# Router scores computed as 64 more columns of z, and the last output share and the gated z cut into smaller pieces

## The chip, the cores and the metric

One Trainium2 chip, 8 cores. Each core takes 128 of the 1024 query rows (2 batches of 512) and runs the whole network on them, without talking to the others. The metric is the device time of the slowest core, in microseconds (us).

## What is computed

The reference is four blocks, each added to x. The last block is what the change touches, with the output product of the block before it.

```python
x = x + _L0_xattn_ref(_layernorm(x), ctx, ...)      # fake-quantised x @ ctx
x = x + _L0_ffn_ref(_layernorm(x), ...)             # base product + LoRA experts, top 2 of 8
x = x + _L1_xattn_ref(_layernorm(x), ctx, mask, ...)  # 32 heads, 8 key/value heads, softmax, out @ o_proj_w.T
x = x + _L1_ffn_ref(_layernorm(x), A_w, B_w, Wq_w, keys)

def _L1_ffn_ref(x, A_w, B_w, Wq_w, keys):
    q = jnp.einsum('bsd,rd->bsr', x, Wq_w)            # 1024 -> 16
    scores = jnp.einsum('bsr,er->bse', q, keys)       # 16 -> 64 experts
    top_vals, top_idx = jax.lax.top_k(scores, 16)
    gate = one_hot(top_idx) * softmax(top_vals)       # summed over the 16 places
    z = jnp.einsum('bsd,nd->bsn', x, A_w)             # 1024 -> 512 = 64 experts x 8
    return jnp.einsum('bsn,on->bso', z * gate, B_w) * SCALING
```

## The kernel before

Five queues (TensorE, VectorE, ScalarE, GpSimd, and SyncE for all DMAs) run programs written out by hand, in an order that tables of numbers set; semaphores tie them together. Every weight and activation is split into a high and a low fp16 part; `product` computes each block as three matmuls (high x high, high x low, low x high). ScalarE makes the high part (`high`), VectorE the low part (`low`), and a weight arrives in pieces through a ring of five staging buffers.

The program has three stretches. In the **unit passes** (index u, 0 to 34) TensorE makes V, K and Q tiles of 24 matmuls each; `turn_unit` transposes the normalised unit before it, and `between(u)` slips in work of the first blocks. In the **tile passes** (t, 0 to 31) each t is one attention head: `score(t+3)`, `turn(t)` (8 transposes of the softmaxed tile), then `weigh` (probabilities by V) or `share` (a group of 4 heads by its output weights O0 to O7, added into x in two halves of 512 columns). The **end** is what follows t = 31, and the change is mostly there:

- `weigh_half(1)`, then the last group's share: for each half of its heads, both column halves n. Between them a product with one column (`w_mean`) gives the row mean of what the share will add, so that VectorE can centre x and write h = (x - centre) * rstd early and add the share to h by columns (L961). Each of these adds is followed by four transposes (L1065) of one half of h, which ScalarE and VectorE split into `ht`.
- `rq_pass` (L1296): 24 matmuls of 128 columns give the 16 router values transposed. ScalarE copies them (`rq`), and one fp32 matmul with `keys` (L1320) gives the 64 scores.
- `z_pass` (L1303): z in two halves of 256 columns, 24 matmuls each.
- VectorE: three Newton steps for 1/std of the last layernorm (`gain`), twice `max` and `match_replace` for the top 16, with ScalarE's exp between; then `gate_z` (L1018) multiplies z by the gates, half by half.
- `turn_z` (L1327) transposes the gated half; ScalarE and VectorE split it into `zt`; `y_half` multiplies by B; VectorE adds each of three column pieces into x (L1039) and SyncE sends it out.

A and B weights lie where keys and values of attention lay (`k_mem`, `v_mem`), so their pieces are split once enough scores are done.

## Time and profile before

| | us |
|---|---|
| runs: median (lowest to highest) | 466.6 (422.96 to 503.52) |
| profiled execution, its own time | 423.09 |
| its span, first to last instruction, slowest core (7) | 421.3 |
| spans of the eight cores | 420.4 to 421.3 |
| TensorE busy / VectorE / ScalarE / GpSimd | 414.5 / 354.0 / 272.5 / 1.3 |

The three runs shown are 503.52, 466.6 and 422.96. The profiled execution is within 0.03% of the lowest. TensorE's granted clock is full (2.4 GHz) through it, on every core 0.998 or more of it. All times below are of core 7 of this execution, counted from the span's start. A matmul's duration in a timeline row reaches from issue to the end of its write; the rate is the distance between starts (a merged row of n matmuls lasts n distances and some 0.16 us).

### The profile page before, as it was taken

The page shows a single profiled execution, that of the slowest core. Times are in us where ns is not written, and L with a number is a line of the kernel's source. Part 1 is how long each engine was busy: PE and PEld are TensorE (multiplying, and loading weights), DVE is VectorE, ACT ScalarE, POOL GpSimd, SP SyncE. Part 2 cuts the span into 40 slices and gives each one's busy share as a digit, 9 for nine tenths or more (in the row PEclk, how much of TensorE's full clock was granted, in tenths as well). Part 3 has the DMA queues.
Part 4 walks back from the last instruction along what each step waited for, and adds up shares of the span by engine and source line. Part 5 has one row for each costly group of instructions (what it writes and reads, how often), then busy time and mean ns, then how long its engine had stood idle before and what let it go on. Part 6 is the DMA issues. An engine that isn't in the chain of part 4 may idle for free.

```text
span 421.3 us, 6169 instructions; the slowest of 8 cores (420.4 to 421.3 us)
## 1 busy us (share of the span) xinstructions
PE 414.5 (98%) x2203; PEld 218.0 (52%) x2203; DVE 354.0 (84%) x781; ACT 272.5 (65%) x541; POOL 1.3 (0%) x10
## 2 busy tenths in 40 slices
PE   8999999999999999999999999999999999999996
PEld 3444444454455545555545555555555555556664
DVE  1779986982589999799995989999989999999764
ACT  2749664233256654666645868999989898899230
POOL 1000000000000000000000000000000000000000
PEclk9999999999999999999999999999999999999999
DMA  7899998471836777586772341274546575664001
GB/s 131 267 302 266 262 251 242 107 174 50 186 84 171 193 188 193 89 188 188 170 178 33 100 101 51 66 177 109 142 116 134 154 203 143 167 174 120 2 1 50
DMA packets 18782, 62.36 MB, mean 148 GB/s; under 512 B 2368, under 2 KB 2752, under 8 KB 18752
## 3 DMA queue, kind: packets, MB, share of 16 engines
q1 hardware_dynamic: 18752, 61.98, 57.3%
q8 instruction: 17, 0.28, 0.3%
q14 instruction: 13, 0.11, 0.1%
HBM read 61.45 MB, written 0.52 MB: 147 GB/s over the span
## 4 chain that ended last, share of the span: by engine, by line
PE 95%; DMA 2%; DVE 1%; ACT 0%; issue 0%; SPq 0%; DVEq 0%
PE psum L1096 49%; PE psum L1051 14%; PE psum L1173 10%; PE psum L1202 9%; PE psum L1188 7%; PE psum L1107 2%; DMA v_mem<-in_ctx_t 2%; PE psum L1215 1%; PE psum L1127 1%; PE psum L1065 1%; PE psum L1303 0%; PE psum L1296 0%; DVE h L961 0%; DVE c_mem L834 0%; PE psum L1327 0%
## 5 line engine op out<-in xcount | busy, mean ns | idle before, releaser
L1096 PE MATMUL psum<-w_mem,c_mem 128*128 128x512 f16 x768 | 169.7, 379 | 1.0 <-DVE w_mem L839 0.6
L1096 PEld LDWEIGHTS psum<-w_mem,c_mem 128*128 128x128 f16 x768 | 75.0, 98 | 88.7 <-DVE w_mem L839 1.1
L653 DVE SCALAR_TENSOR_TENSOR w_mem<-stage,w_mem 128x1024 f16<-128x1024 f32 x84 | 100.3, 1219 | 1.1 <-ACT w_mem L477 0.2
L480 ACT ACTIVATE w_mem<-stage 128x1024 f16<-128x1024 f32 x80 | 82.1, 1069 | 2.0 <-DMA stage<-in_wblk 1.1
L527 ACT ACTIVATE junk<-psum 128x128 bf16<-128x128 f32 x96 | 25.4, 281 | 51.2 <-PE psum L1096 51.2
L1173 PE MATMUL psum<-k_mem,q_mem 128*128 128x512 f16 x192 | 46.7, 379 | 0.0
L1051 PE MATMUL psum<-w_mem,h_mem 128*128 128x512 f16 x192 | 44.1, 379 | 0.0
L616 ACT ACTIVATE c_mem<-psum 128x512 f16<-128x512 f32 x64 | 34.8, 598 | 13.2 <-PE psum L1188 13.1
L1096 PE MATMUL psum<-w_mem,ht 128*128 128x512 f16 x192 | 42.9, 379 | 0.0
L859 DVE CUSTOM_DVE_ANT_0 w_mem<-psum,maskt 128x1024 f32<-128x1024 f32 x32 | 38.9, 1217 | 3.6 <-issue 3.3
L922 DVE TENSOR_TENSOR c_mem<-psum,c_mem 128x512 f16<-128x512 f32 x64 | 41.1, 684 | 0.4 <-ACT c_mem L616 0.4
L566 ACT ACTIVATE w_mem<-w_mem,stat 128x1024 f32<-128x1024 f32 x32 | 37.0, 1158 | 2.5 <-DVE stat L859 2.4
L1202 PE MATMUL psum<-c_mem,v_mem 128*128 128x512 f16 x168 | 38.5, 379 | 0.0
L518 ACT ACTIVATE v_mem<-psum 128x512 f16<-128x512 f32 x16 | 9.5, 594 | 39.5 <-PE psum L1096 39.5
L1188 PE MATMUL psum<-ident,w_mem 128*128 128x128 f32 x256 | 33.2, 273 | 0.0
L1188 PEld LDWEIGHTS psum<-ident,w_mem 128*128 128x128 f32 x256 | 29.9, 140 | 6.3 <-issue 0.2
L1096 PEld LDWEIGHTS psum<-w_mem,ht 128*128 128x128 f16 x192 | 18.8, 98 | 21.1
L1173 PEld LDWEIGHTS psum<-k_mem,q_mem 128*128 128x128 f16 x192 | 18.7, 98 | 21.1 <-DVE q_mem L716 0.5
L579 ACT ACTIVATE w_mem<-w_mem,stat 128x1024 f32<-128x1024 f32 x25 | 28.9, 1156 | 0.0
L1051 PEld LDWEIGHTS psum<-w_mem,h_mem 128*128 128x128 f16 x192 | 18.6, 98 | 19.3 <-DVE h_mem L877 0.2
L1202 PEld LDWEIGHTS psum<-c_mem,v_mem 128*128 128x128 f16 x168 | 16.4, 98 | 16.7
L724 DVE SCALAR_TENSOR_TENSOR v_mem<-psum,v_mem 128x512 f16<-128x512 f32 x16 | 11.0, 687 | 15.8 <-ACT v_mem L518 15.8
(164 smaller groups left out, 396.9 us busy)
## 6 DMA issues: line engine op xcount, KB each, us to landing
stage<-in_wblk SPq DMA_DIRECT2D x92, 512.0 KB, 5.4
k_mem<-in_ctx_kn SPq DMA_DIRECT2D x8, 512.0 KB, 7.3
v_mem<-in_ctx_t SPq DMA_DIRECT2D x5, 512.0 KB, 6.7
stage<-in_wblk SPq DMA_DIRECT2D x8, 256.0 KB, 8.8
v_mem<-in_ctx_t SPq DMA_DIRECT2D x6, 256.0 KB, 8.7
stage<-in_wra SPq DMA_DIRECT2D x1, 544.0 KB, 8.5
xa<-in_x SPq DMA_DIRECT2D x1, 512.0 KB, 6.9
stage<-in_lora_b SPq DMA_DIRECT2D x1, 512.0 KB, 8.3
```

Of the source, the lines that this page charges most:

```text
L480: nc.scalar.activation(parts(q, 0), staged(q), ACT.Copy, scale=WSC).then_inc(w_hi, 1)
L566: nc.scalar.activation(prob[r], prob[r], ACT.Exp, bias=stat[:, 0, r:r + 1], scale=-1.0, accum_out=stat[:, 1, r:r + 1]).then_inc(exped, 1)
L579: nc.scalar.activation(prob[r], prob[r], ACT.Copy, scale=stat[:, 2, r:r + 1]).then_inc(normed[0], 1)
L616: nc.scalar.activation(pt[g % 2][0][:, 4 * c:4 * c + 4, i * P:(i + 1) * P], turn_bank[c].rearrange("p (k n) -> p k n", k=4), ACT.Copy).the ...
L653: nc.vector.scalar_tensor_tensor(parts(q, 1), staged(q), WSC, parts(q, 0), ALU.mult, ALU.subtract)\
L859: nc.vector.tensor_tensor_reduce(out=prob[r].rearrange("p (n w) -> p n w", n=2), in0=psum[:, score_bank(t):score_bank(t) + 2, :], in1=mask ...
L922: nc.vector.tensor_tensor(part[1], turn_bank[c].rearrange("p (k n) -> p k n", k=4), part[0], ALU.subtract).then_inc(p_lo, 1)
L1051: ins = nc.tensor.matmul(dst, left[k][l], right[k][r], start=(first and k == 0 and (l, r) == PASSES[0]), stop=(last and k == n - 1 and (l, ...
L1096: ins = nc.tensor.matmul(bank[u % UNIT_BANKS], left, w[r][:, k, :], start=(k == 0 and (l, r) == PASSES[0]), stop=(k == KC - 1 and (l, r) = ...
L1173: ins = nc.tensor.matmul(bank[score_bank(t) + n], qt[l][:, t, :], kt[r][:, g, n * W512:(n + 1) * W512], start=((l, r) == PASSES[0]), stop= ...
L1188: ins = nc.tensor.transpose(turn_bank[c][:, j * P:(j + 1) * P], prob[t % RING_E][:, k * P:(k + 1) * P], ident[:, :])
L1202: ins = nc.tensor.matmul(value_bank(g), v[l][:, g // HG, k, g % HG * P:(g % HG + 1) * P], pt[g % 2][r][:, k, :], start=(k == 0 and (l, r) ...
```

## The change

1. **A merged router weight.** The 16-wide router weight and the keys are multiplied once, on TensorE, during the unit passes: GpSimd clears the left half of h (free between its third use and the end), SyncE loads `keys` eight times along its diagonal, TensorE transposes `wq` after unit 26 and multiplies it with this block-diagonal matrix in one fp32 call of 512 columns after unit 27. ScalarE and VectorE split the result into `m_s`. After score 15 GpSimd copies both parts beside the A weights, which now lie with a row of 576 columns (64 + 512). The score of tile 0 waits for `mix_lo`, the last piece of A for score 19.
2. **Scores as columns of z.** `rq_pass`, its copy and the keys matmul are gone from the end; z's first half has 320 columns, 64 of them the scores. VectorE takes the maxima from PSUM; the exp's bias is made by ScalarE.
3. **The last share in column pieces** of 512, 256 and 256, the first with the mean product between its head halves; the transposes of h stand between the pieces, each piece is added to h and right behind to x, and z's passes go by halves of the contraction.
4. **Gated z in parts** of 128, 128 and 256 columns, each with its own gate, transposes, split and product with B.

```diff
+        wa_s = [k_mem[:, 2 * l * BLK:2 * l * BLK + KC * WIDE].rearrange("p (k n) -> p k n", k=KC) for l in range(2)]
...
+        GATED = (range(0, 1), range(1, 2), range(2, BC))
+        zt_bank = [bank[5], bank[6], bank[7]]
+        z_half = [z_bank[0][:, NX:NX + BOT // 2], z_bank[1][:, BOT // 2:BOT]]
+        mix_bank, sco = bank[6], z_bank[0][:, 0:NX]
...
+        H_PIECES = ((0, slice(0, W512)), (1, slice(0, W512 // 2)), (1, slice(W512 // 2, W512)))
+
+        def last_share(n, cols):
+
+            return (bank[5] if cols.start else share_bank[n])[:, cols]
...
                         sp.dma_start(maskt[:, :], mask).then_inc(mask_in, 16)
                         sp.dma_start(wq[:, :], wqr).then_inc(router_in, 16)
-                        sp.dma_start(keys[:, :], keys_t).then_inc(router_in, 16)
+                        sp.wait_ge(mix_clear, 1)
+                        for k in range(KC):
+                            sp.dma_start(h[k * RD:(k + 1) * RD, k * NX:(k + 1) * NX], keys_t).then_inc(router_in, 16)
...
+                pool.wait_ge(h_turned, 4)
+                nc.gpsimd.memset(h[:, 0:KC * NX], 0.0).then_inc(mix_clear, 1)
+                pool.wait_ge(mix_lo, 1)
+                pool.wait_ge(scored, TILES // 2)
+                for l in range(2):
+                    nc.gpsimd.tensor_copy(wa_s[l][:, :, 0:NX], m_s[l][:, :].rearrange("p (k n) -> p k n", k=KC))\
+                        .then_inc(mix_moved, 1)
...
+                    if (item, c) == (A_ITEM, PIECES - 1):
+                        act.wait_ge(scored, 5 * HG)
...
+                    if u == MIX_WITH - 1:
+                        act.wait_ge(wq_turned, 1)
+                        nc.scalar.activation(hg[:, :], mix_bank[:, 0:KC * RD], ACT.Copy).then_inc(wq_copied, 1)
+                    if u == MIX_WITH:
+                        act.wait_ge(mix_done, 1)
+                        nc.scalar.activation(m_s[0][:, :], mix_bank, ACT.Copy, scale=WSC).then_inc(mix_hi, 1)
...
-                    if t == ROUTER_WITH:
-                        act.wait_ge(router_in, 32)
-                        nc.scalar.activation(wq_s[0][:, :], wq[:, :], ACT.Copy, scale=WSC).then_inc(wq_hi, 1)
...
+                square_sum(0)
+                last_high(0)
+                square_sum(1)
+                square_sum(2)
+                last_high(1)
                 act.wait_ge(exp2_ask, 1)
-                nc.scalar.activation(ex2, sco, ACT.Exp, scale=st[:, 19:20], bias=sc2[:, 0:1]).then_inc(exp2_done, 1)
-                for half in range(2):
-                    act.wait_ge(z_turned, half + 1)
-                    nc.scalar.activation(zt_half(0, half), zt_turned(half), ACT.Copy).then_inc(z_hi, 1)
+                nc.scalar.activation(sc2[:, 0:1], m16[:, 0, 0:1], ACT.Copy, scale=rs[:, 0:1]).then_inc(exp2_biased, 1)
+                act.wait_ge(exp2_biased, 1)
+                act.wait_ge(exp2_ask, 2)
...
+                        nc.vector.scalar_tensor_tensor(m_s[1][:, :], mix_bank, WSC, m_s[0][:, :],
+                                                       ALU.mult, ALU.subtract).then_inc(mix_lo, 1)
...
+                def h_add(i):
+                    dve.wait_ge(share_done, 2 * (NG - 1) + i + 1)
+                    n, cols = H_PIECES[i]
+                    nc.vector.scalar_tensor_tensor(h_piece(i), last_share(n, cols), first_w, h_piece(i), ALU.mult, ALU.add)\
+                        .then_inc(h_done, 1)
+
+                def last_add(i):
+                    n, cols = H_PIECES[i]
+                    nc.vector.scalar_tensor_tensor(x_half(n)[:, cols], last_share(n, cols), IWSC, x_half(n)[:, cols],
+                                                   ALU.mult, ALU.add).then_inc(last_used, 1)
+
+                def last_low(c):
+                    dve.wait_ge(h_hi, 5 + c)
+                    nc.vector.tensor_tensor(ht[1][:, 4 * c:4 * c + 4, :], h4_bank[c].rearrange("p (k n) -> p k n", k=4),
+                                            ht[0][:, 4 * c:4 * c + 4, :], ALU.subtract).then_inc(h_lo, 1)
+
+                var, half_y, gain_w = st[:, 14:15], st[:, 13:14], st[:, 16:17]
+                root = Links(dve, root_links)
+
+                h_add(0)
+                last_add(0)
+                h_add(1)
+                last_add(1)
+                last_low(0)
+                h_add(2)
+                last_add(2)
                 dve.wait_ge(sq_summed, 2)
-                var, half_y = st[:, 14:15], st[:, 13:14]
-                root = Links(dve, root_links)
                 root(nc.vector.tensor_tensor(var, sq_sum[:, 0:1], sq_sum[:, 1:2], ALU.add))
                 root(nc.vector.tensor_scalar(var, var, 1.0 / D, first_eps, ALU.mult, ALU.add))
+                dve.wait_ge(sq_summed, 3)
+                root(nc.vector.scalar_tensor_tensor(var, sq_sum[:, 2:3], 1.0 / D, var, ALU.mult, ALU.add))
...
+                last_low(1)
+                root_step()
+                root.wait()
                 root_square()
                 root_scale()
                 root_step()
                 root.wait()
                 root_square()
-                dve.wait_ge(sc_done, 1)
-                link.mark(nc.vector.tensor_copy(sco, rq_bank[:, 256:256 + NX]))
-                root_scale()
-                chain_wait()
-                link.mark(nc.vector.max(m16[:, 0, :], sco))
-                root_step()
-                chain_wait()
-                link.mark(nc.vector.match_replace(rep2a, m16[:, 0, :], sco, -BIG))
-                root.wait()
-                root_square()
-                chain_wait()
-                link.mark(nc.vector.max(m16[:, 1, :], rep2a))
                 root_scale()
                 root_step()
                 root.wait()
-                nc.vector.tensor_scalar(sc2[:, 0:1], m16[:, 0, 0:1], -1.0, gain, ALU.mult, ALU.mult).then_inc(exp2_ask, 1)
+                root.mark(nc.vector.tensor_scalar(gain_w, gain, IWSC, None, ALU.mult))
+                root(nc.vector.tensor_scalar(rs[:, 0:1], gain, -IWSC, None, ALU.mult))
+                dve.wait_ge(z_done, 1)
+                dve.sem_inc(gate, 1)
+                link.mark(nc.vector.max(m16[:, 0, :], sco))
+                link.wait()
+                dve.sem_inc(exp2_ask, 1)
+                link.mark(nc.vector.match_replace(rep2a, m16[:, 0, :], sco, -BIG))
...
                 gate_z(0)
-                share_add(NG - 1, 0)
+                gate_z(1)
                 gated_low(0)
-                gate_z(1)
-                share_add(NG - 1, 1)
                 gated_low(1)
+                gate_z(2)
+                link(nc.vector.scalar_tensor_tensor(rep2a, rep2b, -BIG, ex2, ALU.is_equal, ALU.mult, accum_out=sc2[:, 1:2]))
+                gated_low(2)
...
+                        pe.wait_ge(router_in, 16 * (KC + 1))
+                        pe.wait_ge(h_lo, 4)
+                        nc.tensor.transpose(mix_bank[:, 0:KC * RD], wq[:, :], ident[:, :]).then_inc(wq_turned, 1)
+                    if u == MIX_WITH:
+                        pe.wait_ge(wq_copied, 1)
+                        nc.tensor.matmul(mix_bank, hg[:, :], h[:, 0:KC * NX], start=True, stop=True).then_inc(mix_done, 1)
...
+                        pe.wait_ge(mix_lo, 1)
...
+                def last_piece(i):
+                    n, cols = H_PIECES[i]
+                    product(last_share(n, cols), *last_parts(range(HG), n, cols)).then_inc(share_done, 1)
+
+                def last_turn(c, chunks):
                     for k in chunks:
-                        ins = nc.tensor.matmul(rq_bank[0:RD, 0:P], wq_v[l][:, k, :], ht[r][:, k, :],
-                                               start=(k == 0 and (l, r) == (0, 0)), stop=(k == KC - 1 and (l, r) == (0, 1)))
-                    return ins
+                        ins = nc.tensor.transpose(h4_bank[c][:, k % 4 * P:(k % 4 + 1) * P], h[:, k * P:(k + 1) * P], ident[:, :])
+                    if k % 4 == 3:
+                        ins.then_inc(h_turned, 1)
...
+                product(share_bank[0], *last_parts(range(HG // 2), 0, whole), last=False)
+                pe.wait_ge(o_lo, NG + 1)
+                pe.wait_ge(mean_lo, 1)
+                product(mean_bank, [[x[:, i * P:(i + 1) * P] for x in ot[(NG - 1) % 2]] for i in range(HG)],
+                        [[x[:, i:i + 1] for x in w_mean] for i in range(HG)]).then_inc(mean_done, 1)
+                product(share_bank[0], *last_parts(range(HG // 2, HG), 0, whole), first=False).then_inc(share_done, 1)
+                pe.wait_ge(share_used, added(NG - 2, 1))
+                last_piece(1)
+                pe.wait_ge(h_done, 4)
+                last_turn(0, range(4))
+                last_piece(2)
+                pe.wait_ge(h_done, 5)
+                last_turn(1, range(4, 6))
...
-                for c in range(2):
-                    pe.wait_ge(h_hi, 5 + c)
-                    for l in range(2):
-                        rq_pass(l, 0, range(4 * c, 4 * c + 4))
-                    z_pass(0, 0, 0, range(4 * c, 4 * c + 4))
-                for c in range(2):
-                    pe.wait_ge(h_lo, 5 + c)
-                    ins = rq_pass(0, 1, range(4 * c, 4 * c + 4))
-                ins.then_inc(rq_done, 1)
-                z_pass(0, 0, 1, range(3 * KC // 4))
-                pe.wait_ge(rq_copied, 1)
-                nc.tensor.matmul(rq_bank[:, 256:256 + NX], rq[:, :], keys[:, :], start=True, stop=True).then_inc(sc_done, 1)
-                z_pass(0, 0, 1, range(3 * KC // 4, KC))
-                z_pass(0, 1, 0).then_inc(z_done, 1)
...
+                pe.wait_ge(mix_moved, 2)
+                halves = range(KC // 2), range(KC // 2, KC)
+                pe.wait_ge(h_hi, 5)
+                z_pass(0, 0, 0, halves[0])
+                pe.wait_ge(h_done, 6)
+                last_turn(1, range(6, 8))
+                z_pass(0, 0, 1, halves[0])
+                pe.wait_ge(h_lo, 5)
+                z_pass(0, 1, 0, halves[0])
+                pe.wait_ge(h_hi, 6)
+                z_pass(0, 0, 0, halves[1])
+                z_pass(0, 0, 1, halves[1])
+                pe.wait_ge(h_lo, 6)
+                z_pass(0, 1, 0, halves[1]).then_inc(z_done, 1)
...
                 z_pass(1, 0, 0)
                 z_pass(1, 0, 1)
                 turn_z(0)
+                turn_z(1)
                 z_pass(1, 1, 0).then_inc(z_done, 1)
                 split_wait(pe, "B")
-                y_half(0, 0)
-                turn_z(1)
-                for n, cols in LAST_PIECES[1:]:
-                    y_half(n, 0, cols)
-
                 for n, cols in LAST_PIECES:
-                    y_half(n, 1, cols).then_inc(y_done, 1)
+                    y_part(n, cols, 0)
+                    y_part(n, cols, 1)
+                    if n == 0:
+                        turn_z(2)
+                for n, cols in LAST_PIECES:
+                    y_part(n, cols, 2).then_inc(y_done, 1)
```

On TensorE the unit passes, rows of before (w_mem and c_mem are weights and context, ht the normalised x, ident,h_mem the transposes of a unit):

```order
L1096 MATMUL psum<-w_mem,c_mem 128x512 x24
L1107 MATMUL psum<-ident,h_mem 128x128 x4
L1096 MATMUL psum<-w_mem,ht 128x512 x24
L1107 MATMUL psum<-ident,h_mem 128x128 x4
L1096 MATMUL psum<-w_mem,c_mem 128x512 x24
```

The same place now, with the transpose of wq and the product of the merged weight:

```order
L1164 MATMUL psum<-w_mem,c_mem 128x512 x24
L1175 MATMUL psum<-ident,h_mem 128x128 x4
L1228 MATMUL psum<-ident,wq 128x128
L1164 MATMUL psum<-w_mem,ht 128x512 x24
L1175 MATMUL psum<-ident,h_mem 128x128 x4
L1231 MATMUL psum<-h,hg 128x512
L1164 MATMUL psum<-w_mem,c_mem 128x512 x24
```

Two instructions came in; nothing left this place. TensorE at the end, before, from the last share on (h_mem is the attention output, k_mem the A weights, v_mem the B weights, c_mem the gated z):

```order
L1051 MATMUL psum<-w_mem,h_mem 128x512 x12
L1051 MATMUL psum<-w_mean,h_mem 128x1 x12
L1051 MATMUL psum<-w_mem,h_mem 128x512 x12
L1065 MATMUL psum<-ident,h 128x128 x8
L1296 MATMUL psum<-ht,wq_s 16x128 x8
L1303 MATMUL psum<-k_mem,ht 128x256 x4
...
L1320 MATMUL psum<-keys,rq 128x64
L1303 MATMUL psum<-k_mem,ht 128x256 x26
L1327 MATMUL psum<-ident,c_mem 128x128 x2
```

And now:

```order
L1119 MATMUL psum<-w_mem,h_mem 128x512 x6
L1119 MATMUL psum<-w_mean,h_mem 128x1 x12
L1119 MATMUL psum<-w_mem,h_mem 128x512 x6
L1119 MATMUL psum<-w_mem,h_mem 128x256 x12
L1361 MATMUL psum<-ident,h 128x128 x4
L1119 MATMUL psum<-w_mem,h_mem 128x256 x12
L1361 MATMUL psum<-ident,h 128x128 x2
L1389 MATMUL psum<-k_mem,ht 128x320 x4
L1361 MATMUL psum<-ident,h 128x128 x2
L1389 MATMUL psum<-k_mem,ht 128x320 x20
L1389 MATMUL psum<-k_mem,ht 128x256 x16
L1414 MATMUL psum<-ident,c_mem 128x128 x2
```

The mean product moved ahead by six matmuls, the transposes of h went between pieces, and the 24 router matmuls and the keys call are gone, for 24 matmuls of z with 320 columns in place of 256. On VectorE the end, before, around the first maxima (st holds the Newton steps):

```order
L978 TENSOR_TENSOR st<-st 128x1
L997 MAX m<-c_mem 128x8
L982 SCALAR_TENSOR_TENSOR st<-st 128x1
L1000 MATCH_REPLACE c_mem<-m,c_mem 128x64
L974 SCALAR_TENSOR_TENSOR st<-st 128x1
L1004 MAX m<-c_mem 128x8
```

And now:

```order
L1048 SCALAR_TENSOR_TENSOR st<-st 128x1
L1067 TENSOR_SCALAR st<-st 128x1
L1068 TENSOR_SCALAR rs<-st 128x1
L1071 MAX m<-psum 128x8
L1074 MATCH_REPLACE c_mem<-m,psum 128x64
L1077 MAX m<-c_mem 128x8
```

The Newton steps (on st) stood between the search's instructions and now stand ahead of it, seven of them behind the second low part of ht.

## Rows read from the trace of the kernel before

**Rows 1.** The page, busy time of each engine.
```profile
PE 414.5 (98%) x2203; PEld 218.0 (52%) x2203; DVE 354.0 (84%) x781; ACT 272.5 (65%) x541; POOL 1.3 (0%) x10
```

**Rows 2.** Busy time by stretch: PE, PEld, DVE, ACT, POOL, clock, DMA.
```profile
170.00:182.00 12.00, 12.00 (x62) 5.97 (x60) 10.46 (x30) 7.91 (x29) 0.00 (x0) 1.00 0.46 113
...
300.00:310.00 10.00, 10.00 (x56) 5.58 (x55) 9.96 (x18) 9.92 (x16) 0.00 (x0) 1.00 0.58 157
```

**Rows 3.** Timeline of TensorE, the end: start, duration, instruction.
```profile
396.41 2.75 PE L1051 MATMUL psum<-w_mem,h_mem 128*128 128x512 f16 x12
399.00 0.45 PE L1051 MATMUL psum<-w_mean,h_mem 128*128 128x1 f16 x12
399.30 2.75 PE L1051 MATMUL psum<-w_mem,h_mem 128*128 128x512 f16 x12
401.89 0.60 PE L1065 MATMUL psum<-ident,h 128*128 128x128 f32 x4
402.90 0.66 PE L1065 MATMUL psum<-ident,h 128*128 128x128 f32 x4 [0.41 <-DVE h L961]
403.48 0.61 PE L1296 MATMUL psum<-ht,wq_s 128*16 128x128 f16 x8
...
406.96 0.43 PE L1320 MATMUL psum<-keys,rq 16*128 16x64 f32 x2
407.32 3.01 PE L1303 MATMUL psum<-k_mem,ht 128*128 128x256 f16 x26
410.67 0.44 PE L1327 MATMUL psum<-ident,c_mem 128*128 128x128 f32 x2 [0.34 <-DVE c_mem L1018]
...
413.64 4.08 PE L1051 MATMUL psum<-v_mem,c_mem 128*128 128x256 f16 x30
```

**Rows 4.** Timeline of VectorE, the end.
```profile
399.91 0.16 DVE L957 SCALAR_TENSOR_TENSOR st<-psum,st 128x1 f32<-128x1 f32 x1 [1.20 <-PE psum L1051]
...
400.95 0.75 DVE L961 SCALAR_TENSOR_TENSOR h<-psum,st,h 128x512 f32<-128x512 f32 x1
...
406.28 0.16 DVE L974 SCALAR_TENSOR_TENSOR st<-st 128x1 f32<-128x1 f32 x1
406.48 0.16 DVE L978 TENSOR_TENSOR st<-st 128x1 f32<-128x1 f32 x1
...
407.80 0.23 DVE L997 MAX8 m<-c_mem 128x8 f32<-128x64 f32 x1
...
410.19 0.42 DVE L1018 SCALAR_TENSOR_TENSOR c_mem<-psum,c_mem 128x256 f32<-128x256 f32 x1
```

**Rows 5.** Timeline of ScalarE, the end.
```profile
402.53 0.60 ACT L499 ACTIVATE ht<-psum 128x512 f16<-128x512 f32 x1 [5.54 <-PE psum L1065]
```

**Rows 6.** Instructions on the tile keys: durations min, median, max.
```profile
L1320 PE MATMUL psum<-keys,rq x2: 270/294/318, 407.0 to 407.1; 16*128 16x64 f32 x2
```

**Rows 7.** Timeline of TensorE in the unit passes.
```profile
101.48 0.27 PE L1142 MATMUL psum<-ident,hg 128*128 128x128 f32 x1
101.59 0.59 PE L1051 MATMUL psum<-w_mem,ht 128*128 128x512 f16 x2
...
186.26 0.60 PE L1107 MATMUL psum<-ident,h_mem 128*128 128x128 f32 x4
```

**Rows 8.** Timeline of VectorE in the unit passes.
```profile
184.32 0.69 DVE L734 TENSOR_TENSOR h_mem<-psum,ss 128x512 f32<-128x512 f32 x1
```

**Rows 9.** Timeline of SyncE's queue after K1's first piece.
```profile
155.25 0.43 SPq L450 DMA_DIRECT2D keys<-in_keys_t  x1
158.63 1.46 SPq L408 DMA_DIRECT2D stage<-in_wblk  x2
```

**Rows 10.** Timeline of GpSimd, the start.
```profile
1.49 0.29 POOL L465 TENSOR_SCALAR_AFFINE_SELECT ident<-ident 128x128 f32<-128x128 f32 x1 [0.23 <-POOL off L462]
```

**Rows 11.** Timeline of VectorE, then TensorE, in tile pass 13.
```profile
303.06 1.28 DVE L922 TENSOR_TENSOR c_mem<-psum,c_mem 128x512 f16<-128x512 f32 x2
305.80 0.38 PE L1188 MATMUL psum<-ident,w_mem 128*128 128x128 f32 x2
```

More of the change, by code:

```diff
@@ new lines, in turn_z, with y_part @@
+                def turn_z(i):
+                    pe.wait_ge(zg_done, i + 1)
+                    pe.wait_ge(last_used, 3)
+                    for j, k in enumerate(GATED[i]):
+                        ins = nc.tensor.transpose(zt_bank[i][:, j * P:(j + 1) * P], zg[:, k * P:(k + 1) * P], ident[:, :])
+                    ins.then_inc(z_turned, 1)
+                def y_part(n, cols, i):
+                    pe.wait_ge(z_lo, i + 1)
+                    return product(y_piece(n, cols), [[x[:, k, :] for x in zt] for k in GATED[i]],
+                                   [[x[:, k, n * W512 + cols.start:n * W512 + cols.stop] for x in wb] for k in GATED[i]],
+                                   first=i == 0, last=i == len(GATED) - 1)
```

176 lines of the change are left out of this document (85 added, 91 removed).

## The prediction

> **What bounds the kernel now.** I read the page's busy times first: TensorE has work for 414.5 of 421.3 us, VectorE for 354.0 [rows 1]. Then the stretches: in the unit passes and in the tile passes TensorE's row is full, 12.00 of 12 and 10.00 of 10 us, at full clock [rows 2]. So until about 396 us an instruction added to TensorE costs its whole length, and one added elsewhere costs nothing while its engine keeps its lead. In the same rows VectorE has 10.46 of 12 and 9.96 of 10, so the leads are small and have to be checked one by one. Last the timeline of the end [rows 3 to 5]: there TensorE and a chain of small VectorE instructions take turns, and nearly every wait of TensorE for VectorE is found there. The last matmul ends at 413.64 + 4.08 = 417.72.
>
> Rates, from distances between starts in [rows 3]: 512 columns (396.41 to 399.00) / 12 = 0.216 us; 256 columns (3.01 - 0.16) / 26 = 0.109; so 320 columns 0.135. A transpose of 128 fp32 columns costs 0.11 (101.48 to 101.59) [rows 7].
>
> **Part 1, the merged weight in the unit passes.** TensorE gets one transpose, 0.11, and one fp32 product of 512 columns. No such product stands in the trace. The transposes carry fp32 at 0.11 per 128 columns, and the keys call shows that one fp32 call is two matmuls [rows 6]: 2 x 4 x 0.109 = 0.87. From below, one pass at the fp16 rate, 0.22. From above, the keys call itself, 64 columns from 406.96 to 407.32 [rows 3], times eight: 2.9. The keys call is short and its time may be mostly its weight loads, so I take the value built on the transposes, of whose shape (128 partitions) the product is. Added: 0.11 + 0.87 = 1.0 us, bounds 0.33 and 3.0. It is all on the path, since TensorE is full there.
>
> Cover for the rest. ScalarE copies 128 and 512 columns more, VectorE makes one low part of 512 columns (0.69, as L734 [rows 8]). VectorE finishes the normalised unit at 184.32 + 0.69 = 185.01, TensorE turns it at 186.26 [rows 7, 8]: a lead of 1.25 us, and the next unit's turn on TensorE itself comes 1.0 later. So the 0.69, and a wait for ScalarE's copy of some tenths, stay hidden. If the cover were gone it would cost at most 0.7. In the tile passes one copy of ScalarE and one of VectorE go; TensorE does not wait for them, so nothing is gained.
>
> SyncE gets a wait for GpSimd's clearing and seven more issues. The clearing waits for the transposes behind unit 17; SyncE comes there some five unit passes later, at 155 [rows 9], so the wait is over by then, and only weight loads are queued behind it. One issue holds the queue 0.43, with gaps 0.47; seven are 3.3 us, and the queue idled from 155.68 until 158.63 [rows 9]. The next weight load starts some 0.4 late; five staging buffers ahead of use, that is nothing. GpSimd's two copies into A's rows, behind score 15, are waited for only at the end, 90 us on.
>
> **Part 2, the end.** I walk the new order with these rates, from 396.41.
> - Share half (6 x 0.216) to 397.70, mean product 0.30 as between 399.00 and 399.30. VectorE took up the mean 0.91 after that product's first issue (399.00, 399.91) [rows 3, 4]: now at 398.61. From there to the first add into h it took 1.04 (400.95 - 399.91): 399.65, where the share's first piece is just done (six more matmuls, 399.30, and 0.16). The add ends at 400.40.
> - Meanwhile TensorE does the second piece, 12 x 0.109, to 400.61. Then four transposes (0.44), the third piece (1.31), two transposes: 402.57. Before, TensorE finished its share at 401.89, then transposed four, stood from 402.33 to 402.90, and transposed four again [rows 3]. The stand is gone, since a piece of product covers each add; the second-half columns are added by VectorE in two instructions instead of one, some 0.15 more on an engine that has time here.
> - z's first half: 24 x 0.135 = 3.24. Before, from 403.48 to the end of its 24th matmul at 407.32 + 10 x 0.109 = 408.41, that is 4.93: 24 router matmuls (1.65), the keys call (0.36) and 24 x 0.109. With the last two transposes and a wait of a tenth for the last add, the first half is done at **406.1** instead of 408.4. The splits of ht lie inside it: after the transposes ScalarE needs 0.60 [rows 5] and its squares 0.6 each; I get the second high part at 404.3 where TensorE wants it at 404.5, and the second low part at 405.2 where it wants it at 405.6. That cover is thin, a few tenths.
> - The scores are then in PSUM at 406.3. But VectorE is not ready: behind the second low part (from 404.5, 0.6) stand seven Newton instructions at 0.195 (406.28 to 406.48 [rows 4]), 1.4, and two scalings, 0.4: the first MAX is at 406.85. From MAX to gate it was 410.19 - 407.80 = 2.39 with five Newton instructions between. Without them and with a shorter second maximum chain 1.6 to 2.39; I take 1.6, since each of the instructions that leave is a tenth or more. The gate of 128 columns takes 0.28 (0.42 for 256). First gated part at **408.75**; before, 410.61, and TensorE began to transpose at 410.67.
> - TensorE has done the first two passes of z's second half at 407.87 (16 x 0.109) and stands 0.9 us. The new bound is the small-operand chain, not TensorE.
> - From the first gated transpose on, TensorE took 417.72 - 410.67 = 7.05 before. Now: two transposes some 0.35, z's third pass 0.87, y 12 x 0.216 + 24 x 0.109 = 5.2, transposes 0.22, end 0.16: 6.8. Each split of a part is covered by the pass or by the first products of y.
> Last matmul at 415.55, 2.15 us earlier. The final adds and DMAs are the same.
>
> **Sum.** Against the profiled execution's own 423.09 (span 421.3, 1.8 around it): 423.09 - 2.15 + 1.0 = **421.9 us**. The median shown, 466.6, is of three runs of which two lie far above the profiled one; the forecast is for executions like the lowest (422.96), and a comparison of medians of unlike runs says nothing on it.
>
> **Bounds.** If the product costs 0.33: 421.3. If VectorE's chain were no bound at all (gate ready at 407.87): 0.9 less, 421.0. If MAX to gate stays 2.39: 422.7.
>
> **Rival 1, the fp32 product is dear, and the kernel gets slower.** One mechanism in one place, behind unit 27, where TensorE is full. By the keys call's rate it costs 2.9 + 0.11; then 423.09 - 2.15 + 3.0 = 423.9. It decides from 2.15 us on. For it: it is the only true fp32 product in the trace, and its two matmuls start 0.16 apart for 64 columns. Against: each had a weight load of its own length beside it, which does not grow with columns. Chance 0.12.
>
> **Rival 2, the thin covers in the end don't hold.** TensorE waits for ht's parts or for an add of h, and the search begins later: three places with a few tenths of slack, ScalarE now having five instructions in a row there. Half of the 2.15 is lost: 423.0. For it: before, every one of these hand-overs cost 0.3 to 0.4. Against: each is placed behind 0.5 to 1.3 us of matmuls. Chance 0.22.
>
> **Rival 3, GpSimd holds up VectorE.** Its copies fall in tile pass 12 or 13, where VectorE is 99.6% busy [rows 2]. VectorE's low parts of a tile, 303.06 + 1.28 = 304.34, are waited for by the transposes at 305.80 [rows 11], a lead of 1.4 us. A GpSimd instruction took 0.29 for 128 columns [rows 10], so at most 1.2 for 512, 2.4 for both. If VectorE stands for all of it, TensorE stands 1.0: 422.9. For: no row shows the two at work together. Against: between 301.9 and 304.3 VectorE mostly reads PSUM. Chance 0.06. The Trainium skill, "SBUF — State Buffer", section "SBUF: two separate sides", has it that VectorE with two SBUF inputs and GpSimd reading SBUF take one port pair in turn, each for a whole instruction; by that rule the low parts of weights are the instructions that would stand, and no row of before shows it.
>
> **Rival 4, the change gains more:** the search is quicker than I take it and the product cheap, 421.2. Chance 0.10. The forecast, within 0.5 of 421.9, has 0.50.
>
> **Range and chances.** 421.0 to 424.0 holds the forecast, its bounds and all rivals' values; spread between executions (0.13 between the lowest and the profiled one) widens it to **420.8 to 424.1**. A measurement of this kernel tells about 2% (8 us) from no change, and no case comes near that. Faster by over 2%: 0.01. Slower: 0.02, for a stall in the tile passes that repeats, which nothing shows. Within: 0.97.
>
> **What the profile after would show.** Right: two fp32 matmuls behind unit 27, together near 0.9 us, and every later unit and tile about 1.0 late; the mean product about 1.3 after its old place minus that shift, that is 397.7 + 1.0; no wait of TensorE between the transposes of h; first half of z done 2.3 earlier in relation; a stand of about 0.9 before the first gated transpose, released by the gate; 6.8 from there. Wrong: a distance of over 2 us behind unit 27; waits of TensorE for ht; MAX later than 0.6 behind z's first half; any wait of TensorE between 165 and 395 us.

## The result, and the profile after

The changed kernel takes **422.02 us** (median of 14 runs), the kernel before 423.21 (median of 14). The ratio is 0.9978, with a 95% interval of 0.9971 to 0.9985; executions in which one die ran disturbed are left out of it. The forecast was 421.9, in a range of 420.8 to 424.1. The profiled execution took 421.80 (span 420.0), before 423.09 (span 421.3). Below, times of core 7 are compared, as ahead of the prediction. Lengths inside the end are the same on all eight cores to 0.02, but the cores reach it at different moments (396.45 to 397.91 now, 395.98 to 396.89 before), so tenths can be read from lengths, not from one core's start times.

The page, for [rows 1]: TensorE has 0.6 us less work, GpSimd 2.1 more.

```profile
PE 413.9 (99%) x2192; PEld 218.4 (52%) x2192; DVE 354.9 (84%) x787; ACT 272.9 (65%) x545; POOL 3.4 (1%) x13
```

TensorE's timeline behind units 26 and 27 (start, duration, instruction), where [rows 7] had only transposes between the products. A distance between starts is what an instruction costs there:

```profile
175.53 0.27 PE L1228 MATMUL psum<-ident,wq 128*128 128x128 f32 x1
175.63 5.34 PE L1164 MATMUL psum<-w_mem,ht 128*128 128x512 f16 x24
...
181.25 1.02 PE L1231 MATMUL psum<-h,hg 128*128 128x512 f32 x2
182.11 5.34 PE L1164 MATMUL psum<-w_mem,c_mem 128*128 128x512 f16 x24
```

The transpose costs 0.10 and the fp32 product 0.86, together 0.96. The last share starts at 397.42 instead of 396.41, 1.01 later, but 0.1 of that is a later start of the core: counted from SyncE's load of keys (155.25 [rows 9], now 155.36) it is 0.90, and 0.90 to 0.95 over the eight cores.

TensorE's end, for [rows 3]:

```profile
397.42 1.46 PE L1119 MATMUL psum<-w_mem,h_mem 128*128 128x512 f16 x6
398.72 0.44 PE L1119 MATMUL psum<-w_mean,h_mem 128*128 128x1 f16 x12
399.02 2.77 PE L1119 MATMUL psum<-w_mem,h_mem 128*128 128x512 f16 x18
401.62 0.60 PE L1361 MATMUL psum<-ident,h 128*128 128x128 f32 x4
402.06 1.47 PE L1119 MATMUL psum<-w_mem,h_mem 128*128 128x256 f16 x12
403.37 0.38 PE L1361 MATMUL psum<-ident,h 128*128 128x128 f32 x2
...
404.39 4.63 PE L1389 MATMUL psum<-k_mem,ht 128*128 128x320 f16 x36
409.85 0.53 PE L1414 MATMUL psum<-ident,c_mem 128*128 128x128 f32 x2 [0.84 <-DVE c_mem L1086]
...
412.60 4.08 PE L1119 MATMUL psum<-v_mem,c_mem 128*128 128x256 f16 x30
```

The wait of 0.41 for h is gone [rows 3]. One wait is left, 0.84 us before the first gated transpose. I call it **the stand**. The distance from the start of the last share to the start of the last row, which has 30 matmuls before and after, I call the length of **the end**. It was 413.64 - 396.41 = 17.23 and is now 412.60 - 397.42 = 15.18: 2.05 shorter. With 0.96 more ahead of it, 1.1 is left, and the ratio gives 0.9 (0.6 to 1.2). The final adds and DMAs are the same.

VectorE's end, for [rows 4]:

```profile
399.63 0.16 DVE L1004 SCALAR_TENSOR_TENSOR st<-psum,st 128x1 f32<-128x1 f32 x1 [0.23 <-DVE st L1000]
...
400.67 0.75 DVE L1009 SCALAR_TENSOR_TENSOR h<-psum,st,h 128x512 f32<-128x512 f32 x1
...
404.30 0.15 DVE L1033 TENSOR_TENSOR st<-sq_sum 128x1 f32<-128x1 f32 x1
...
405.39 0.69 DVE L1019 TENSOR_TENSOR ht<-psum,ht 128x512 f16<-128x512 f32 x1
...
407.73 0.23 DVE L1071 MAX8 m<-psum 128x8 f32<-128x64 f32 x1 [0.17 <-DVE rs L1068]
...
408.55 0.23 DVE L1077 MAX8 m<-c_mem 128x8 f32<-128x64 f32 x1
...
409.50 0.49 DVE L1086 SCALAR_TENSOR_TENSOR c_mem<-psum,c_mem 128x128 f32<-128x128 f32 x2
```

z's first half with the scores is done at 404.39 + 20 x 0.135 = 407.1. VectorE reaches its first MAX at 407.73, because the last Newton steps and two scalings stand ahead of it. So the row of small VectorE instructions, from L1033 to the gate L1086, sets the end, and TensorE waits for it.

SyncE's queue, for [rows 9], and GpSimd beside VectorE in the tile passes (core 7):

```profile
155.36 4.49 SPq L478 DMA_DIRECT2D h<-in_keys_t  x8
159.90 5.90 SPq L434 DMA_DIRECT2D stage<-in_wblk  x4
```

```profile
301.76 1.22 DVE L702 SCALAR_TENSOR_TENSOR w_mem<-stage,w_mem 128x1024 f16<-128x1024 f32 x1
```

```profile
302.39 1.61 POOL L500 COPY k_mem<-m_s 128x512 f16<-128x512 f16 x2 [176.67 <-PE psum L1249]
```

Eight issues take 4.54 us on this core, 0.57 each (0.49 to 0.61 over the eight cores), and the next weight load starts 1.27 later than before. TensorE has no wait between 165 and 395 us all the same. VectorE's low part beside the copies kept its 1.22, and the copies took 1.61 together.

### The profile page after: what moved, and what is told of

It reads as the page before. It is cut to its first block, busy times and chain, and to the rows that moved or that the text cites. A ratio compares the mean times of both kernels' runs of the same rounds, so it can differ in the third digit from the quotient of the medians.

```text
span 420.0 us, 6172 instructions; the slowest of 8 cores (418.8 to 420.0 us)
## 1 busy us (share of the span) xinstructions
PE 413.9 (99%) x2192; PEld 218.4 (52%) x2192; DVE 354.9 (84%) x787; ACT 272.9 (65%) x545; POOL 3.4 (1%) x13
## 4 chain that ended last, share of the span: by engine, by line
PE 95%; DMA 2%; DVE 2%; issue 0%; ACT 0%; SPq 0%; DVEq 0%
PE psum L1164 49%; PE psum L1119 14%; PE psum L1249 10%; PE psum L1278 9%; PE psum L1264 7%; PE psum L1175 2%; DMA stage<-in_wblk 2%; PE psum L1291 1%; PE psum L1195 1%; PE psum L1133 0%; PE psum L1126 0%; DVE ht L1019 0%; PE psum L1389 0%; PE psum L1231 0%; PE psum L1414 0%
## 5 line engine op out<-in xcount | busy, mean ns | idle before, releaser
L1119 PE MATMUL psum<-w_mem,h_mem 128*128 128x512 f16 (+1 forms) x204 | 44.2, 366 | 0.0
L1119 PEld LDWEIGHTS psum<-w_mem,h_mem 128*128 128x128 f16 x204 | 19.7, 98 | 18.3 <-DVE h_mem L930 0.2
```

The source lines that it names most:

```text
L1119: ins = nc.tensor.matmul(dst, left[k][l], right[k][r], start=(first and k == 0 and (l, r) == PASSES[0]), stop=(last and k == n - 1 and (l, ...
```

## The experiments

The theory behind the first runs was the prediction's: TensorE is full up to the end, so what is added there costs its length; in the end the chain of small VectorE instructions is the bound, and each of parts 3 and 4 removes a term of the sum. The rivals: the fp32 product costs nothing or much more, or the gain comes from the smaller router work alone. Ratios are against the kernel before, run beside each kernel. The kernels' line numbers differ by a few from those above.

**The fp32 product twice** (the second writes the same result).

```diff
+                        nc.tensor.matmul(mix_bank, hg[:, :], h[:, 0:KC * NX], start=True, stop=True)
```

> The changed kernel with the fp32 product of the merged weight made twice behind unit 27. Theory: TensorE is full there, so the second product costs its own length, 0.86 us from start to start in the trace of the changed kernel: the end begins 0.86 later on the same core, and the time is 0.8 to 0.9 us above the changed kernel, some 0.3 us below the kernel before. Rival (the product is hidden by slack that TensorE gets back later, or the gain of the end grows with it): under 0.3 us.

Measured: 423.06 us, ratio 0.9999 (0.9989 to 1.0009), by the ratios 0.9 above the changed kernel, as expected. SyncE and TensorE, core 7:

```profile
154.72 4.33 SPq L478 DMA_DIRECT2D h<-in_keys_t  x8
...
180.62 1.02 PE L1231 MATMUL psum<-h,hg 128*128 128x512 f32 x2
181.48 1.02 PE L1232 MATMUL psum<-h,hg 128*128 128x512 f32 x2
182.34 5.34 PE L1164 MATMUL psum<-w_mem,c_mem 128*128 128x512 f16 x24
```

Each costs 0.86, and the end keeps its length (397.64 to 412.81, 15.17). Its start is only 0.22 later than in the changed kernel, not the 0.86 expected, since this core started earlier; counted from the load of keys it is 242.92 instead of 242.06, which is the 0.86. An instruction added here is on the path with its whole length; the fp32 product isn't dear.

**Part 4 undone: gated z in halves.**

```diff
-        GATED = (range(0, 1), range(1, 2), range(2, BC))
+        GATED = (range(0, 2), range(2, BC))
```

> The changed kernel with part 4 undone: gated z in two halves of 256 columns. Theory: the first gated transpose waits for a gate of 0.42 in place of 0.28 us (0.15 later), and the chain transpose, high part, low part of 256 columns is some 0.25 longer than of 128, of which the third z pass hides all but a few tenths. Expected: end 0.3 to 0.5 us longer than in the changed kernel. Rival: the parts bring nothing since the fixed cost of more instructions eats it, under 0.1 us.

Measured: 422.34 us, ratio 0.9980 (0.9970 to 0.9991). The end on core 7 runs from 398.48 to 414.00, 15.52, so part 4 is worth 0.34, within the 0.3 to 0.5 expected. The times differ by 0.32, which lies inside the intervals and shows nothing by itself; the length does, since it is 15.52 or 15.53 on all eight cores.

**Part 3 undone: the last share in halves again**, with squares and transposes in the old order; the two adds into x (`last_add`), which stood behind the gate in the kernel before, stay ahead of the Newton steps. The core of the edit:

```diff
-        H_PIECES = ((0, slice(0, W512)), (1, slice(0, W512 // 2)), (1, slice(W512 // 2, W512)))
+        H_PIECES = ((0, slice(0, W512)), (1, slice(0, W512)))
...
-                h_add(2)
-                last_add(2)
+                last_add(0)
+                last_low(1)
+                last_add(1)
...
-                last_low(1)
```

> The changed kernel with part 3 undone: the last share in two halves of 512 columns with the mean product after both first head halves, and all eight transposes of h behind the share; scores still columns of z. Theory: the mean product is back 1.3 us later, the stand of 0.57 us between the transposes returns, and the second low part ends earlier in relation to the share's end. First half of z is done 0.7 to 1.0 us later than in the changed kernel; the search waits for it, so the end is 0.5 to 0.9 us longer. Rival: VectorE's Newton chain bounds the search anyway, then under 0.2 us.

Measured: **425.13 us**, ratio 1.0051 (1.0035 to 1.0067), 3.1 above the changed kernel. Theory and rival both missed: 0.5 to 0.9 and under 0.2 were expected. Two things are in it. On core 7, whose clock stays full, the end is 396.64 to 413.51, 16.87, which is 1.69 longer. TensorE is through with its own work only 0.6 later, and the stand grows from 0.84 to 1.97. VectorE shows why:

```profile
405.20 0.68 DVE L1013 SCALAR_TENSOR_TENSOR xa<-psum,xa 128x512 f32<-128x512 f32 x1
405.88 0.16 DVE L1031 TENSOR_TENSOR st<-sq_sum 128x1 f32<-128x1 f32 x1
...
408.65 0.23 DVE L1066 MAX8 m<-psum 128x8 f32<-128x64 f32 x1 [0.17 <-DVE rs L1063]
...
410.42 0.49 DVE L1081 SCALAR_TENSOR_TENSOR c_mem<-psum,c_mem 128x128 f32<-128x128 f32 x2
```

The small-operand chain begins behind two low parts and two adds into x, 9.24 after the start of the share; with part 3 it begins at 404.30 - 397.42 = 6.88 and has the second low part in its middle. MAX comes at +12.01 instead of +10.31: those 1.70 are the 1.69. So the rival was right that the Newton chain bounds the search, and wrong that this makes part 3 worthless, since the chain itself comes later.

VectorE's order is not the only thing that holds the chain back. Its first instruction adds up sums of squares (`sq_sum`) that ScalarE makes. The last of them, here (share_halves), in the changed kernel, and then the start of the chain in the kernel before:

```profile
405.66 0.19 ACT L673 ACTIVATION_READ_ACCUMULATOR junk<-h 128x1 f32 x1
```

```profile
404.41 0.19 ACT L673 ACTIVATION_READ_ACCUMULATOR junk<-h 128x1 f32 x1
```

```profile
405.65 0.16 DVE L969 TENSOR_TENSOR st<-sq_sum 128x1 f32<-128x1 f32 x1 [0.73 <-ACT junk L632]
```

Without part 3 the sums are complete at 405.85, 9.21 behind the start of the share, when VectorE's last add ends too (405.88); with it at 404.60, +7.18. In the kernel before VectorE stood idle 0.73 for them, and its chain began at 405.65 - 396.41 = +9.24 as well, with both adds into x behind the gate. Moving VectorE's adds alone would thus not have started the chain earlier. What part 3 does is bring h's pieces, and with them ScalarE's squares, forward by 2.0.

The rest is the clock. On six of eight cores it fell behind the stand; core 5 (columns: stretch, length, busy PE, PEld, DVE, ACT, POOL, granted clock, DMA):

```profile
408.00:412.00 4.00, 2.43 (x21) 1.83 (x19) 3.01 (x19) 0.70 (x2) 0.00 (x0) 1.00 0.00 0
412.00:414.00 2.00, 1.61 (x11) 1.26 (x12) 0.99 (x5) 0.48 (x2) 0.00 (x0) 0.81 0.00 0
414.00:416.00 2.00, 2.00 (x6) 0.74 (x5) 0.56 (x3) 0.00 (x0) 0.00 (x0) 0.50 0.00 0
```

```profile
412.39 0.53 PE L1405 MATMUL psum<-ident,c_mem 128*128 128x128 f32 x2 [1.97 <-DVE c_mem L1081]
...
413.98 2.77 PE L1114 MATMUL psum<-v_mem,c_mem 128*128 128x512 f16 x6
```

A granted clock of 0.50 is the 1.2 GHz level. Six matmuls take 2.77 there instead of 1.46.

**Parts 1 and 2 alone** (the two undoings above, of part 4 and of part 3, together).

> Parts 1 and 2 alone: merged router weight and scores as columns of z, with share and gated z in halves as before. Theory: the end saves 24 router matmuls and the keys call (2.0 us) less 24 x 0.026 for the wider z (0.6), so 1.4 us, of which the Newton chain takes back some tenths since the search no longer covers it; 1.0 us are paid for the product in the unit passes. Expected: within 0.5 us of the kernel before (ratio 0.999 to 1.001). Rival: the merged weight is the whole gain, then 1 us below the kernel before.

Measured: **425.30 us**, ratio 1.0058 (1.0042 to 1.0074): slower than before, which was not expected. On core 0, at full clock throughout:

```profile
396.71 2.75 PE L1112 MATMUL psum<-w_mem,h_mem 128*128 128x512 f16 x12
...
403.20 0.66 PE L1354 MATMUL psum<-ident,h 128*128 128x128 f32 x4 [0.41 <-DVE h L1008]
...
410.97 0.44 PE L1403 MATMUL psum<-ident,c_mem 128*128 128x128 f32 x2 [2.10 <-DVE c_mem L1081]
...
413.95 4.08 PE L1112 MATMUL psum<-v_mem,c_mem 128*128 128x256 f16 x30
```

The end is 17.24 long, against 17.23 before. TensorE has less to do in it and stands the difference: 2.10 instead of 0.34 at the gate, with the 0.41 for h there in both [rows 3]. The gate on VectorE, which it waits for, starts 13.78 behind the start of the share in both (410.49 here, 410.19 before [rows 4]). So the work taken off TensorE bought nothing, the product ahead cost its 0.96, and on five cores the clock fell as well.

**Parts 3 and 4 alone** (the old router work at the end, no merged weight).

> Parts 3 and 4 without parts 1 and 2: share and gated z in pieces as in the changed kernel, but the 24 router matmuls and the keys call in the end, placed as early as ht allows, and no fp32 product in the unit passes. Theory: parts 1 and 2 gain nothing once VectorE's chain bounds the search, since they only lengthen TensorE's stand; here the router's 2.0 us of TensorE fill that stand. The end is 0.3 to 0.6 us longer than the changed kernel's 19.26 (core 7, from the last share's first matmul to the last matmul's end), the unit passes are 0.97 shorter: 0.4 to 0.7 us below the changed kernel, ratio to before 0.996 to 0.997, no stand above 0.3 us at the gate. Rival: scores that come later delay the search by more than the stand, the end is 1 us or more longer, and parts 1 and 2 are worth their price.

Measured: 421.86 us, ratio 0.9972 (0.9961 to 0.9984), the same as the whole change within the intervals, where 0.4 to 0.7 less was expected. The end is 396.31 to 412.45, 16.14, and TensorE does not stand at the gate:

```profile
407.05 2.79 PE L1365 MATMUL psum<-k_mem,ht 128*128 128x256 f16 x24
409.70 0.52 PE L1397 MATMUL psum<-ident,c_mem 128*128 128x128 f32 x2
```

```profile
407.22 0.22 DVE L1046 COPY c_mem<-psum 128x64 f32<-128x64 f32 x1 [0.69 <-PE psum L1389]
...
409.35 0.49 DVE L1062 SCALAR_TENSOR_TENSOR c_mem<-psum,c_mem 128x128 f32<-128x128 f32 x2
```

VectorE waits 0.69 for the scores of the keys call (L1389), and its gate starts at +13.04 instead of +12.08; its first part is ready just as TensorE is through with z. So the rival's mechanism is the one at work, scores that come later delay the search, and its size (1 us or more) was missed by little. Here parts 1 and 2 would shorten the end by 16.14 - 15.18 = 0.96, more than the 0.3 to 0.6 expected, and they cost 0.96 ahead of it. They break even.

**The stand filled.** This was to test whether the stand brings the clock down: the kernel of part 3 undone got eight matmuls of 512 columns into an idle bank ahead of the first gated transpose.

```diff
+                pe.wait_ge(last_used, 2)
+                warm(bank[7], 8)
```

> share_halves with 8 matmuls on constants (1.73 us, results unused) in TensorE's stand before the first gated transpose, and nothing else changed. Theory: in share_halves the granted clock fell from 2.4 to 1.2 GHz on six of eight cores behind a stand of 2.0 us, and that is what makes its slowest core 2.4 us slower than its undisturbed core 7's end tells; with the stand filled the clock stays full on every core, all ends last 20.9 us, and the time falls from 425.1 to about 423.7. Rival: the lower clock has another cause (then it stays, and the time too).

Measured: 423.51 us, ratio 1.0011 (1.0001 to 1.0020), as expected, 1.6 below the same kernel without them. All eight cores have a mean granted clock of 1.000. Core 7:

```profile
408.79 1.89 PE L1121 MATMUL psum<-ones 128*128 128x512 f16 x8
410.92 0.53 PE L1405 MATMUL psum<-ident,c_mem 128*128 128x128 f32 x2 [0.24 <-DVE c_mem L1081]
...
413.67 4.08 PE L1114 MATMUL psum<-v_mem,c_mem 128*128 128x256 f16 x30
```

The end is again 16.87 (396.80 to 413.67), as on core 7 without them. Eight useless matmuls made the kernel faster, and only through the clock.

**GpSimd's copies 24 times** instead of twice.

```diff
-                for l in range(2):
+                for j in range(24):
+                    l = j % 2
+                    if j >= 2:
+                        pool.wait_ge(mix_moved, j - 1)
```

> The changed kernel with GpSimd's copies of the merged weight made 24 times in place of 2, each behind the last but one, some 20 us of the tile passes. Theory (GpSimd stands, not VectorE): in the changed kernel the first copy took 1.05 and the second 0.61 us, and VectorE's low part beside it kept its 1.22; so here VectorE's durations keep their values, copies take 0.6 to 1.8 us, and the time is within 0.3 us of the changed kernel. Rival (VectorE stands for a whole copy, as the rule of one port pair in turn has it): low parts of weights beside a copy take up to 0.6 us more, VectorE has no slack there, and the time is 1 to 5 us longer.

Measured: 422.01 us, ratio 0.9979 (0.9970 to 0.9989): no time. The end stays at 15.18. VectorE, core 7, with the copies from 302.16 to 319.4:

```profile
305.07 1.45 DVE L705 SCALAR_TENSOR_TENSOR w_mem<-stage,w_mem 128x1024 f16<-128x1024 f32 x1
...
318.82 1.70 DVE L705 SCALAR_TENSOR_TENSOR w_mem<-stage,w_mem 128x1024 f16<-128x1024 f32 x1
...
321.04 1.21 DVE L705 SCALAR_TENSOR_TENSOR w_mem<-stage,w_mem 128x1024 f16<-128x1024 f32 x1
```

The four low parts beside the copies took 1.41 to 1.70 instead of 1.21, so VectorE does stand, 0.2 to 0.5 each, against the theory, which had its durations unchanged; the rival's price in time did not come either. The copies took 0.61 at best and up to 1.60, so GpSimd stands too. VectorE's instructions that read PSUM kept their 1.21 and 1.28. That fits each engine waiting for the rest of one instruction of the other, and VectorE's lead over TensorE took up all of it. The Trainium skill, "SBUF — State Buffer", section "SBUF: two separate sides", says that whichever starts first holds the shared ports for its whole instruction; the trace agrees, since no stand of VectorE (0.49 at most) is longer than one copy (0.61) and none of GpSimd's (0.99 at most) longer than one low part (1.22).

**The first MAX ahead of the two scalings**, and the same with half of z's third pass moved ahead of the first gated transpose. If the chain is the bound, what is taken out of it comes off the end.

```diff
-                root.mark(nc.vector.tensor_scalar(gain_w, gain, IWSC, None, ALU.mult))
-                root(nc.vector.tensor_scalar(rs[:, 0:1], gain, -IWSC, None, ALU.mult))
...
+                root.mark(nc.vector.tensor_scalar(gain_w, gain, IWSC, None, ALU.mult))
+                root.mark(nc.vector.tensor_scalar(rs[:, 0:1], gain, -IWSC, None, ALU.mult))
+                root.wait()
```

```diff
+                z_pass(1, 1, 0, halves[0])
...
-                z_pass(1, 1, 0).then_inc(z_done, 1)
+                z_pass(1, 1, 0, halves[1]).then_inc(z_done, 1)
```

> The changed kernel with the two scalings behind the Newton steps issued behind the first MAX instead of ahead of it. Theory: the search is bounded by VectorE's small instructions; scores lie in PSUM at about 0.45 us before MAX starts, the two scalings take 0.4 of that. MAX starts 0.3 to 0.4 earlier, and TensorE's stand before the first gated transpose falls from 0.83 to about 0.45 us; time 0.3 to 0.4 us below the changed kernel. Rival: exp's bias, which needs the scalings, then ends last, and the stand stays above 0.7 us.

> As max_first, and half of z's third pass (4 matmuls, 0.44 us) moved ahead of the first gated transposes. Theory: that half fills the stand, and y starts 0.2 us earlier than in max_first, since the rest of the pass still covers most of the split of the first part; 0.5 to 0.6 us below the changed kernel. Rival: the chain from the gated transpose to y loses its cover, and it is no better than max_first.

Measured: 421.75 us, ratio 0.9970 (0.9960 to 0.9980), end 15.07; and 421.63, ratio 0.9970 (0.9959 to 0.9982), end 14.95. Against 15.18 that is 0.11 and 0.23 less, where 0.35 and 0.5 to 0.6 were expected. The sign is right, the size a third to a half, and the differences in time lie inside the intervals; the lengths of the end agree on all eight cores to 0.02. In the first kernel MAX starts at +10.06, 0.25 earlier, but the stand stays at 0.73, as the rival had it (above 0.7), for another reason than the rival's. The scalings only moved in between: VectorE's next instruction waits for them.

```profile
408.25 0.09 DVE L1075 MATCH_VALUE_LOAD c_mem<-m,psum 128x8 f32 x1 [0.17 <-DVE rs L1071]
```

It starts 0.52 behind MAX (407.73 here too), in the changed kernel 0.38 (407.73 to 408.11). In the second kernel the stand fell to 0.29, since four matmuls (0.43) now fill it, but what was won there is partly lost again: y's first products wait 0.15 for VectorE's split, which had been hidden behind the longer pass.

**The exp's bias made by VectorE**, one scaling less in the chain, on top of the last kernel.

```diff
-                act.wait_ge(exp2_ask, 1)
-                nc.scalar.activation(sc2[:, 0:1], m16[:, 0, 0:1], ACT.Copy, scale=rs[:, 0:1]).then_inc(exp2_biased, 1)
...
+                nc.vector.tensor_scalar(sc2[:, 0:1], m16[:, 0, 0:1], -IWSC, gain, ALU.mult, ALU.mult).then_inc(exp2_ask, 1)
```

> max_first_split with exp's bias made by VectorE between the search's instructions instead of by ScalarE, so that nothing delays match_replace. Theory: match_replace starts 0.37 behind MAX again instead of 0.52, and the chain to the gate is 0.15 shorter; the end falls from 19.03 to 18.9 us on core 7. Rival: exp on ScalarE ends last and nothing is gained.

Measured: **421.34 us**, ratio 0.9959 (0.9945 to 0.9973), the lowest of all; the end is 14.80 (397.36 to 412.16). 0.15 less than the kernel it is built on, as expected; in time the two kernels' intervals overlap. Its stand is 0.15, so this way is nearly used up: TensorE and the chain end together.

## Why the prediction was right, and where it wasn't

The time was right, and so were the walk of the end and the main sizes; what each part of the change contributes was not. Step by step, from the start of the last share (396.41 then, 397.42 now):

| step | forecast | measured |
| --- | --- | --- |
| transpose and fp32 product, ahead of the share | 1.0 | 0.96 |
| mean product | +1.29 | +1.30 |
| its pickup by VectorE | 0.91 later | 399.63 - 398.72 = 0.91 |
| first add into h | +3.24 | +3.25 |
| z's first half done | +9.7 | +9.7 |
| first MAX | +10.44 | +10.31 |
| MAX to gate | 1.6 | 1.77 |
| first gated transpose | +12.34 | +12.43 |
| stand ahead of it | 0.9 | 0.84 |
| from there to the last matmul's end | 6.8 | 412.60 + 4.08 - 409.85 = 6.83 |
| gain in the end | 2.15 | 2.05 |

The fp32 product was priced from transposes and from two matmuls for each call, 0.87; it took 0.86. The keys call, the upper bound (2.9 for 512 columns), was indeed mostly not columns: at the product's rate its 64 columns are 0.11 of its 0.36.

Steps that missed:

- **SyncE's issues.** Forecast 0.47 each and the next load 0.4 late; measured 0.57 and 1.27 on core 7, 0.49 to 0.61 over the cores. The price came from a single load of keys and its neighbours, and eight in a row took longer. It cost nothing, as the conclusion said, since the buffers are far ahead.
- **MAX to gate**, 1.6 forecast, 1.77 measured, inside its bounds of 1.6 to 2.39. MAX itself came 0.13 earlier than forecast, so the two errors nearly cancel, by luck, and the first gated transpose is off by 0.09 only. The reason given was wrong in part as well: it counts five Newton instructions that leave, each worth a tenth or more. The trace of before has four there, and the bias for exp. The two behind the first MAX cost nothing, as the second MAX came 0.81 behind the first with them and comes 0.82 behind it now (407.73 to 408.55). What was saved lies behind it, the last two Newton steps with the bias, and the wait for exp. Before:

```profile
408.61 0.23 DVE L1004 MAX8 m<-c_mem 128x8 f32<-128x64 f32 x1
...
409.93 0.23 DVE L1012 SCALAR_TENSOR_TENSOR c_mem<-c_mem 128x64 f32<-128x64 f32 x1 [0.39 <-ACT c_mem L641]
```

- **Where the gain comes from.** The sum walks TensorE's rows and counts the router matmuls that leave as time won, and names the stand of 0.57 that the pieces cover. The runs say otherwise. What decides is when VectorE starts the gate, behind the start of the share:

| parts in the kernel | gate starts | stand at the gate | end |
| --- | --- | --- | --- |
| none | +13.78 | 0.34 | 17.23 |
| 1, 2 | +13.78 | 2.10 | 17.24 |
| 1, 2, 4 | +13.78 | 1.97 | 16.87 |
| 1, 2, 3 | +12.07 | 0.96 | 15.52 |
| 3, 4 | +13.04 | none | 16.14 |
| all | +12.08 | 0.84 | 15.18 |

Without parts 3 and 4 the removed router work buys nothing (17.24 against 17.23). Part 3 is worth 1.69 to 1.72 in the end, with and without part 4, since VectorE's small-operand chain starts 2.4 earlier; part 4 is worth 0.34 to 0.37. With both in place, parts 1 and 2 are worth 0.96 there and cost 0.96 ahead. The forecast priced the whole right because it walked both engines' rows and took the later at each hand-over. For parts alone the expectations missed: 0.5 to 0.9 for part 3, about nothing for parts 1 and 2 alone, which made the kernel slower.

- **The clock** did not stand in it. It didn't decide, as the stand stayed at 0.84 with the clock at 1.000 on seven cores and 0.999 on one. With the stand near 2 it cost about 1.6 us of the kernel's time.

Of the rivals, the dear product is refuted by its 0.86 and by its doubling. The thin covers held: TensorE has no wait for h or ht. GpSimd does hold up VectorE, but in this kernel its first copy came behind a running low part and stood itself (two copies took 1.61 instead of 1.22); even 24 copies cost nothing. More gain than forecast did not come.

Open: part 3 changes the orders of TensorE, ScalarE and VectorE at once, and these weren't tried apart. That an earlier chain does it is read from the gate's start; how much of it each engine's order brings is not shown. And why some cores kept their clock through a stand of 2 us while others didn't: it was 4 to 6 of eight that lost it in each of the eight executions of the two kernels, and not always the same ones.

## What to carry to other kernels

Where two engines bound a tail in turn, walk both and take the later at each hand-over; a part's value is not its busy time but what is left when the other chain is put beside it, and parts need not add up: here 3 and 4 do, while 1 and 2 are worth nothing without them. Ask what a chain of small instructions waits for on every engine, here ScalarE's squares beside VectorE's own order, before moving it. A small instruction that nothing waits for fits at no cost between two dependent ones. Price an addition in a full stretch by distances between starts. When work is taken off TensorE and its wait grows instead, look at the granted clock behind the wait before reading the time.

## What the runs showed of the hardware that was not expected

- With a stand of TensorE of 1.97 to 2.10 us in the end, the granted clock fell from 2.4 to 1.2 GHz behind it on six of eight cores in one kernel and five of eight in another; with 0.97 and less, or with the stand filled, on none while TensorE had work left. The mean clock of such a core is 0.995 or 0.996 and hardly shows it; the stretch of 2 us does (0.50).
- An fp32 product of 512 columns is two matmuls, together 0.86, four times an fp16 one (0.216).
- VectorE and GpSimd, both on SBUF, lengthened each other: 1.22 to as much as 1.70, and 0.61 to as much as 1.60.
- Eight DMA issues in a row into 16 partitions each held SyncE's queue 0.49 to 0.61 apiece, by core, where a single one [rows 9] held it 0.43.
